# Separate value buffers for odd groups, value products one batch at a time, and a later weight load in a six-layer kernel

## The chip, the cores and the metric

The kernel runs on one core of one Trainium2 chip. The metric is the device time of one execution in microseconds. The core has five engines that run their own instruction lists in order and wait for each other through semaphores: TensorE (PE; its weight loads are listed apart as PEld), VectorE (DVE), ScalarE (ACT), GpSimd (POOL) and SyncE (SP), which only issues transfers here. Each of the first four executes what it is given in program order, so an instruction that waits holds back everything behind it on its engine.

## The reference

The input x has 16 batches of 128 tokens with 256 features. Six layers follow each other: a causal self attention with 16 heads of 16 and rotary embedding, in which each token uses one of two sets of weights (v or l), a cross attention to a context of 128 features with 16 heads of 8, a gated MLP with experts, a second cross attention, a feed-forward layer and two memory fusions. The part that the change touches, cut:

```python
x = rms_norm(hidden_states, ln_in_w)
mixed = jnp.where(vm, x @ v_qkv, x @ l_qkv)
q, k, v = jnp.split(mixed, 3, axis=-1)
q, k = apply_rotary(heads(q), heads(k), position_ids, l)
ctx = sdpa(q, k, heads(v), causal=True)
attn_out = jnp.where(vm, ctx @ v_dense, ctx @ l_dense)
hidden = residual + attn_out
# cross attention: q from rms_norm(hidden), k and v from the context, then its own dense product, added
```

## The kernel before

The tokens are worked in four groups (g = 0 to 3) of four batches (512 tokens). Each attention is one hand-written order over quads: a quad is four heads of one batch, so there are 16 quads to a group and 64 to the layer. `Attention` (its `tensor`, `scalar`, `vector` and `pool`) runs over n. At step n, PE computes the scores of quad n (L410), the value product of quad n - 5 (L424) and the transposes of quad n - 3 (L436). DVE computes the maxima of quad n (L479 in the self attention, L485 in the cross attention), the reciprocal of the sums of quad n - 1 (L492), and copies the transposed quad n - 3 out of PSUM (L504). ACT computes the four exponentials (L453). POOL multiplies by the reciprocals (L463). After every fourth quad `post` (L653) masks the gathered result of a batch on DVE.

Between these, `between(eng, n, slot)` puts other work into three slots of a step. With at = n mod 16, `front` prepares the next group while this one runs, `own` belongs to this group, and `back` finishes the previous group:

- ACT squares x at (0,0) (L258), DVE adds the two halves at (1,1) (L301), PE takes the mean at (2,0) (`mean`, L295), ACT takes the inverse root at (2,0) (L279, L281), DVE scales at (3,0) (L319), POOL masks at (4,0) and (5,0) (L837).
- PE projects queries and keys in steps 6 to 9 (`project`, L351). DVE rotates them (L744, L755, L756).
- They are split into three bf16 parts on ACT (`split.high`, L523, at (9,0) and (11,0); `split.middle`, L533) and DVE (L529, `split.low`, L537, at (11,0) and (13,0)). SP sends each part, as it is there, into the stacks that the scores read (`stack_rows`, L550): 24 transfers of 128 KB for a group of the self attention, 12 for one of the cross attention. At (15,2) PE waits for all of them before the first scores of the next group.
- PE computes the values of the next group in steps 12 and 14, two batches each (`values`, L351), into two banks. `take_values` copies a batch into `val`: batch 0 on DVE at (13,2) and batch 1 on ACT at (13,0) of the group before; batch 2 on ACT at (1,0) and batch 3 on DVE at (5,0) of the group itself (L771 on DVE, L769 on ACT). There is one `val`, so each copy also waits until the previous group has done its value products of that batch.
- PE multiplies the result of the previous group by the dense weights at (5,1) and (5,2) (`output`, L351), DVE adds it to x at (5,2) and (6,2) (L777).

What waits for `take_values` on PE: `values` of batch 2 waits for batches 0 and 1; `mean` at (2,0) waits for both batches on ACT; `output` waits for both on both engines, and for `post` of the fourth batch.

The cross attention that follows has its own block. SP there issues for g = 0 the context of group 0 (L1150), then `load_weights(eng, 2)` (L213), the weights of the MLP, three transfers of 1408 KB, and then the 12 stack transfers of group 0 (L550). Then comes the context of group 1, which PE needs in `project` at (4,0) of the cross attention.

## Time and profile before

| what | value |
|---|---|
| runs | 1293.45, 1303.57, 1298.2 us; median 1298.2 us |
| profiled execution | 1314.09 us, its span 1312.3 us |
| busy share of the span | PE 82%, PEld 52%, DVE 53%, ACT 47%, POOL 26% |
| mean granted TensorE clock | 0.895 |
| self attention, first scores to last product | 55.7 to about 319 us |
| cross attention, first scores | 347.9 us |

The profiled execution took 16 us longer than the median run. Its page gives the busy time and, in forty slices, the granted clock: it is 0.5 to 0.7 in the slices from about 328 to 525 us and 0.8 or more nearly everywhere else. A timeline lists instructions in order of time with the idle time ahead of them and what released them. A wait view adds up idle time by the pair of the waiting and the releasing instruction. A windows view gives busy time, clock and transfers in chosen stretches.

### The profile page before, as it was taken

Reading aid. Unit: us, or ns where it says so; the run is one execution under the profiler, and the core shown is the slowest. Engines: PE = TensorE matmul, PEld = TensorE weight load, DVE = VectorE, ACT = ScalarE, POOL = GpSimd, SP = SyncE. Lnnn points to the kernel's source line nnn. Section 1 sums busy time; section 2 is a strip of 40 time slices with the busy share of each in tenths; the row PEclk is TensorE's granted clock in tenths of the full one; section 3 lists DMA queues with packets and bytes.
Section 4 is the critical chain, followed back from the end, with each engine's and each line's share of the span. In section 5 each row is a group of like instructions: output and inputs, shape, how many; then the busy total and the mean of one; then the engine's idle time right before and its main releaser. Section 6 shows DMA issues by size and latency. Waiting matters only on the chain. (4 is left out here: it accounts for less than half of the span.)

```text
span 1312.3 us, 18537 instructions
## 1 busy us (share of the span) xinstructions
PE 1075.6 (82%) x5792; PEld 678.9 (52%) x5792; DVE 700.2 (53%) x2071; ACT 618.4 (47%) x2044; POOL 340.0 (26%) x279
## 2 busy tenths in 40 slices
PE   3577778777288999799999889898998888886885
PEld 1335344543154455578888335454545546675663
DVE  3457484765366676666453245636546624442664
ACT  1336263453365675634432255524435445533775
POOL 3033333234133344810110122312314230003210
PEclk9888898889567566999999899999999989888998
DMA  5203030302421010200000200000000000001001
GB/s 189 97 2 96 0 97 1 97 1 74 122 57 39 19 49 1 97 1 0 0 0 1 73 9 1 9 1 9 0 1 1 1 20 1 0 0 52 1 16 49
DMA packets 32743, 42.27 MB, mean 32 GB/s; under 512 B 2576, under 2 KB 27792, under 8 KB 32528
## 3 DMA queue, kind: packets, MB, share of 16 engines
q1 hardware_dynamic: 31808, 40.38, 9.6%
q8 instruction: 42, 0.69, 0.2%
q10 hardware_dynamic: 848, 0.83, 0.2%
q14 instruction: 45, 0.37, 0.1%
HBM read 20.23 MB, written 2.10 MB: 17 GB/s over the span
## 5 line engine op out<-in xcount | busy, mean ns | idle before, releaser
L463 POOL TENSOR_TENSOR p<-p,recip 128x512 f32<-128x512 f32 x192 | 209.0, 1089 | 534.1 <-DVE recip L492 534.1
L453 ACT ACTIVATE p<-masked,nmax 128x128 f32<-128x128 f32 x512 | 198.7, 389 | 241.2 <-DVE nmax L479 240.1
L504 DVE COPY pt<-pair 128x512 f32<-128x512 f32 x192 | 130.8, 682 | 150.5 <-PE pair L436 150.3
L436 PE MATMUL pair<-ident,p 128*128 128x128 f32 x768 | 143.3, 320 | 1.2 <-POOL p L463 0.4
L358 PE MATMUL pair<-hid_part,w_part 128*128 128x512 f32 x456 | 121.3, 407 | 11.3 <-DVE hid_part L1782 10.4
L436 PEld LDWEIGHTS pair<-ident,p 128*128 128x128 f32 x768 | 98.3, 160 | 58.7 <-issue 48.0
L453 ACT ACTIVATE p<-pair,nmax 128x128 f32<-128x128 f32 x256 | 90.7, 374 | 78.4 <-DVE nmax L485 74.5
L358 PE MATMUL pair<-xe,w_part 128*128 128x512 f32 x480 | 117.9, 396 | 3.4 <-DVE hid L1275 2.2
L424 PE MATMUL pair<-pt,val 128*32 128x128 f32 (+1 forms) x1536 | 101.1, 317 | 13.3 <-DVE pt L504 13.2
L358 PEld LDWEIGHTS pair<-hid_part,w_part 128*128 128x128 f32 x456 | 89.4, 197 | 32.3 <-issue 13.3
L358 PEld LDWEIGHTS pair<-xe,w_part 128*128 128x128 f32 x480 | 91.0, 190 | 24.8 <-DVE hid L1275 3.1
L453 ACT ACTIVATION_READ_ACCUMULATOR p<-masked,nmax 128x1 f32 x512 | 95.7, 187 | 0.0
L424 PEld LDWEIGHTS pair<-pt,val 128*32 128x32 f32 (+1 forms) x1536 | 50.4, 126 | 71.2 <-issue 48.5
L351 PE MATMUL pair<-norm_xn,weights_b 128*128 128x512 f32 x144 | 71.9, 639 | 8.5 <-DVE norm_xn L319 4.4
L479 DVE CUSTOM_DVE_ANT_0 masked<-pair,bias_row 128x128 f32<-128x128 f32 x256 | 58.8, 286 | 34.7 <-PE pair L410 34.6
L351 PE MATMUL pair<-xe,weights_a 128*128 128x512 f32 x128 | 61.3, 626 | 19.4 <-DVE rot_s L744 6.2
L358 PE MATMUL pair<-xn_part,w_part 128*128 128x512 f32 x240 | 65.2, 415 | 11.5 <-ACT w_part L1739 6.0
L479 DVE CUSTOM_DVE_ANT_0 masked<-pair,causal 128x128 f32<-128x128 f32 x256 | 58.5, 284 | 21.1 <-PE pair L410 21.1
L295 PE MATMUL pair<-norm_sq,mean_w 128*128 128x512 f32 x56 | 39.2, 803 | 35.3 <-DVE norm_sq L301 21.2
L2142 POOL TENSOR_TENSOR x_part<-x_t,x_part 128x1024 fp32r<-128x1024 f32 x8 | 18.8, 2354 | 173.0 <-ACT x_part L2055 173.0
L358 PEld LDWEIGHTS pair<-xn_part,w_part 128*128 128x128 f32 x240 | 47.4, 198 | 26.0 <-issue 16.0
L1534 PE MATMUL pair<-q,weights_b 128*128 128x512 f32 x128 | 57.8, 598 | 0.8 <-DVE q L1481 0.8
(199 smaller groups left out, 1737.7 us busy)
## 6 DMA issues: line engine op xcount, KB each, us to landing
weights_b<-parts SPq DMA_DIRECT2D x36, 128.0 KB
stack<-parts SPq DMA_DIRECT2D x36, 128.0 KB
q_stack<-parts SPq DMA_DIRECT2D x24, 128.0 KB
k_stack<-parts SPq DMA_DIRECT2D x24, 128.0 KB
weights_a<-parts SPq DMA_DIRECT2D x24, 128.0 KB
context<-in_ctx SPq DMA_DIRECT2D x8, 256.0 KB, 3.3
weights_a<-in_w SPq DMA_DIRECT2D x2, 1024.0 KB, 6.9
out_x<-x_t SPq DMA_DIRECT2D x4, 512.0 KB, 3.1
```

The costliest lines, as they stand in the source:

```text
L295: mm = eng.matmul(self.square_bank, mean_w[:], self.sq[:, c, :], start=c == 0, stop=c == chunks - 1)
L351: mm = eng.matmul(to, w, x, start=n == 0, stop=n == len(factors) - 1)
L358: mm = eng.matmul(to, w, x, start=start and n == 0, stop=stop and n == len(passes) - 1)
L424: mm = eng.matmul(self.place(bank[4 + u % 2], k, h), self.value(g, b, q, h), self.pt[:, k % self.depth, h, :], start=self.first(q), stop=True,
L436: mm = eng.transpose(t_pair[:, m % 2, h * SEQ:(h + 1) * SEQ], self.p[:, m % (TURN + 1), h, :], ident[:])
L453: e = eng.activation(self.p[:, n % (TURN + 1), h, :], src, ACT.Exp, bias=self.nmax[:, n % 2, h:h + 1], scale=scale, accum_out=self.sums[:, ...
L463: eng.tensor_tensor(self.p[:, m % (TURN + 1)], self.p[:, m % (TURN + 1)], self.recip[:, m % (TURN + 1)].unsqueeze(2).to_broadcast([P, QUAD ...
L479: eng.tensor_tensor_reduce(out=self.masked[:, n % 2, h, :], in0=s_pair[:, n % 2, h * SEQ:(h + 1) * SEQ], in1=self.mask(g, b), scale=-1.0, ...
L504: eng.tensor_copy(self.pt[:, m % self.depth].rearrange("p h k -> p (h k)"), t_pair[:, m % 2, :]).then_inc(s["pt_ready"].sem, 1)
L1534: mm = eng.matmul(bank[6 + m], w_o1[:, t, m * P:(m + 1) * P], q[g % 2][:, t, :], start=t == 0, stop=t == TILES - 1)
L2142: eng.tensor_tensor(x_parts[1][:], x(u), x_parts[0][:].bitcast(F32), ALU.subtract)\
```

## The change

It has four parts.

- Odd groups get a second value buffer made of unused room: the last 1024 columns of `weights_b` and `rest_mask` (`val_odd`). `take_values` then waits for the group before the last instead of the last one. Two memsets are added on POOL at the start.
- The value products go one batch a step, in steps 11 to 14, in alternating banks. `take_values` follows on DVE at (12,0) and (14,0) and on ACT at (13,0) and (15,0), all of it before the group starts.
- `output` moves from (5,1) and (5,2) to (5,0) and (5,2). The waits of PE for `take_values` at (15,2) go, the one at (8,0) moves to (3,0).
- In the cross attention `load_weights(eng, 2)` is issued after the 12 stack transfers of group 0 instead of ahead of them.

```diff
-            val = sb("val", [P, GROUP, HEADS // QUAD, QUAD, TILE], F32, own)
+            val_even = sb("val", [P, GROUP, HEADS // QUAD, QUAD, TILE], F32, own)
+            half_val = GROUP * HEADS * TILE // 2
+            val_odd = [weights_b[:, weights_b.shape[1] - half_val:], rest_mask[:].bitcast(F32)]
...
             def on_act(b):
-                return b in (1, 2)
...
+                return b % 2 == 1
+
+            def values(eng, g, b):
+                if b < 2:
+                    eng.wait_ge(s["rot_part"].sem, s["rot_part"].upto(g, 6 + 2 * b))
+                else:
+                    out_of = s["v_out_a"] if on_act(b) else s["v_out_d"]
+                    eng.wait_ge(out_of.sem, out_of.upto(g, 1))
+                product(eng, bank[6 + b % 2][:, 0:DIM], [(xe[:, e, c, b * SEQ:(b + 1) * SEQ], w_v[:, e, c, :])
...
-                    elif at in (12, 14):
-                        values(eng, g, at - 12)
+                    elif 11 <= at < 15:
+                        values(eng, g, at - 11)
                 elif (at, slot) == (15, 2):
                     eng.wait_ge(s["stacked"].sem, s["stacked"].upto(g, 4 * SLOTS))
-                    for out_of in (s["v_out_a"], s["v_out_d"]):
-                        eng.wait_ge(out_of.sem, out_of.upto(g, 1))
 
             def pe_own(eng, g, at, slot):
-                if (at, slot) == (8, 0):
+                if (at, slot) == (3, 0):
...
             def pe_back(eng, g, at, slot):
-                if at == 5 and slot > 0:
-                    output(eng, g, slot - 1)
+                if at == 5 and slot in (0, 2):
+                    output(eng, g, slot // 2)
...
-                if g:
-                    att.wait(eng, "ctx_ready", QUADS * (g - 1) + HEADS // QUAD * (b + 1))
+                if g >= 2:
+                    att.wait(eng, "ctx_ready", QUADS * (g - 1))
...
-                elif (at, slot) == (13, 2):
-                    take_values(eng, g, 0)
-
-            def dve_own(eng, g, at, slot):
-                if (at, slot) == (5, 0):
-                    take_values(eng, g, 3)
+                elif at in (12, 14) and slot == 0:
+                    take_values(eng, g, at - 12)
...
-                    if at == 13:
-                        take_values(eng, g, 1)
-
-            def act_own(eng, g, at, slot):
-                if (at, slot) == (1, 0):
-                    take_values(eng, g, 2)
+                    if at in (13, 15):
+                        take_values(eng, g, at - 12)
...
-                    step(eng.memset(val[:], 0.0))
+                    for some in [val_even[:]] + val_odd:
+                        step(eng.memset(some, 0.0))
...
                         eng.dma_start(context[:], a["ctx"][:, g * GT:(g + 1) * GT]).then_inc(s["ctx_loaded"].sem, 16)
-                        if g == 0:
-                            load_weights(eng, 2)
                         if g >= 2:
                             att.wait(eng, "scores_ready", QUADS * (g - 1))
                         for part in range(3):
                             split.part_there(eng, g, 0, part)
                             for i in range(2):
                                 stack_rows(eng, stack[g % 2][i], split.parts[0][:, :, i, :], i, part, 0, SLOTS)
+                        if g == 0:
+                            load_weights(eng, 2)
```

## Rows read from the trace of the kernel before

**Rows 1.** Waits (engine, line, waited for: us, times, longest), self attention, then cross attention.

```profile
PE pair L295 <- ACT val L769: 10.7, 4, 3.2
PE pair L351 <- ACT val L769: 10.5, 3, 3.5
PE pair L351 <- issue: 9.3, 3, 3.1
...
PE pair L410 <- DMA stack<-parts: 21.5, 1, 21.5
```

**Rows 2.** Timeline of PE and PEld (start, us, what, idle before), groups 1 to 3.

```profile
121.47 0.40 PE L410 MATMUL pair<-weights_b,weights_a 96*128 96x128 bf16 x4 [2.27 <-DMA weights_b<-parts]
...
126.80 1.13 PE L295 MATMUL pair<-norm_sq,mean_w 128*128 128x512 f32 x2 [1.20 <-ACT val L769]
...
133.27 0.43 PE L424 MATMUL pair<-pt,val 128*32 128x128 f32 x8 [1.84 <-DVE pt L504]
136.79 6.67 PE L351 MATMUL pair<-mixed,weights_a 128*128 128x512 f32 x8 [3.09 <-issue]
...
143.73 3.60 PE L351 MATMUL pair<-mixed,weights_a 128*128 128x512 f32 x8
...
191.09 0.23 PEld L410 LDWEIGHTS pair<-k_stack,q_stack 96*128 96x128 bf16 x4 [0.21 <-DMA k_stack<-parts]
...
208.28 5.07 PE L351 MATMUL pair<-mixed,weights_a 128*128 128x512 f32 x8 [3.09 <-issue]
...
262.20 0.23 PEld L410 LDWEIGHTS pair<-weights_b,weights_a 96*128 96x128 bf16 x4 [0.33 <-DMA weights_b<-parts]
...
278.70 5.37 PE L351 MATMUL pair<-mixed,weights_a 128*128 128x512 f32 x8 [3.09 <-issue]
```

**Rows 3.** Timeline of DVE and ACT, start of groups 1 and 2.

```profile
125.01 0.66 DVE L301 TENSOR_TENSOR norm_sq<-norm_sq 128x512 f32<-128x512 f32 x1
...
126.33 0.41 ACT L769 ACTIVATE val<-pair 128x128 f32<-128x128 f32 x2
...
130.44 2.17 DVE L319 SCALAR_TENSOR_TENSOR norm_xn<-x_t,scales,norm_rstd 128x512 f32<-128x512 f32 x2
...
134.06 0.72 DVE L653 TENSOR_TENSOR mixed<-pair,expert 128x256 f32<-128x256 f32 x2
...
136.24 0.45 DVE L771 COPY val<-pair 128x128 f32<-128x128 f32 x2
...
195.20 0.66 DVE L301 TENSOR_TENSOR norm_sq<-norm_sq 128x512 f32<-128x512 f32 x1
```

**Rows 4.** Issues of SP for group 2, then the window until its first scores.

```profile
168.96 9.01 SPq L550 DMA_DIRECT2D q_stack<-parts  x12
...
168.96:191.09 22.13, 16.36 (x127) 11.80 (x125) 16.79 (x68) 11.40 (x46) 6.98 (x5) 0.92 0.46 144
```

**Rows 5.** Start of the cross attention: timeline, and one window (clock, transfer share, GB/s last).

```profile
320.48 0.42 SPq L213 DMA_DIRECT2D weights_a<-in_gate  x1
...
326.31 11.45 SPq L550 DMA_DIRECT2D stack<-parts  x12
...
329.70 1.23 DVE L537 TENSOR_TENSOR parts<-res,parts 128x1024 bf16<-128x1024 f32 x1 [1.12 <-ACT parts L533]
...
332.00:334.00 2.00, 0.00 (x0) 0.00 (x0) 0.00 (x0) 0.00 (x0) 0.00 (x0) 0.50 1.08 343
...
347.91 1.03 PE L410 MATMUL pair<-stack 48*128 48x128 bf16 x8 [21.51 <-DMA stack<-parts]
...
362.23 1.91 PE L351 MATMUL pair<-context,weights_b 128*128 128x512 f32 x2
```

**Rows 6.** Timeline of POOL at the start of the kernel.

```profile
21.49 4.09 POOL L602 TENSOR_SCALAR mixed<-pt 128x1536 f32<-128x1536 int32 x1 [18.38 <-DVE p L881]
```

**Rows 7.** Windows: PE busy (count) first, granted clock third from the end.

```profile
376.00:397.00 21.00, 20.48 (x138) 11.79 (x136) 15.34 (x34) 14.49 (x76) 8.91 (x10) 0.50 0.26 64
191.10:195.90 4.80, 2.72 (x37) 1.92 (x36) 4.80 (x29) 4.80 (x22) 2.62 (x3) 1.00 0.00 0
```

More of the change, by code:

```diff
@@ L684, in on_act @@
             def on_act(b):
-                return b in (1, 2)
-            def values(eng, g, first):
-                if first == 0:
-                    eng.wait_ge(s["rot_part"].sem, s["rot_part"].upto(g, 8))
-                for b in (first, first + 1):
-                    if first:
-                        out_of = s["v_out_a"] if on_act(b) else s["v_out_d"]
-                        eng.wait_ge(out_of.sem, out_of.upto(g, 1))
-                    product(eng, bank[7 if on_act(b) else 6][:, 0:DIM], [(xe[:, e, c, b * SEQ:(b + 1) * SEQ], w_v[:, e, c, :])
-                                                             for e in range(2) for c in range(FC)])\
-                        .then_inc(s["v_ready"].sem, 1)
+                return b % 2 == 1
[6 more added lines that the diff above has]
+                product(eng, bank[6 + b % 2][:, 0:DIM], [(xe[:, e, c, b * SEQ:(b + 1) * SEQ], w_v[:, e, c, :])
+                                                         for e in range(2) for c in range(FC)])\
+                    .then_inc(s["v_ready"].sem, 1)
             def mean(eng, g, of=norm, group=None):
@@ L760, in take_values @@
                 eng.wait_ge(s["v_ready"].sem, s["v_ready"].upto(g, b + 1))
-                if g:
-                    att.wait(eng, "ctx_ready", QUADS * (g - 1) + HEADS // QUAD * (b + 1))
-                else:
-                    eng.wait_ge(s["setup_p"].sem, s["setup_p"].upto(0, 4))
-                src = bank[7 if on_act(b) else 6][:, 0:DIM].rearrange("p (c i s d) -> p s c i d", c=FC, i=QUAD, s=2)
+                if g >= 2:
+                    att.wait(eng, "ctx_ready", QUADS * (g - 1))
+                else:
+                    eng.wait_ge(s["setup_p"].sem, s["setup_p"].upto(0, 6))
+                src = bank[6 + b % 2][:, 0:DIM].rearrange("p (c i s d) -> p s c i d", c=FC, i=QUAD, s=2)
                 for half in range(2):
-                    to = val[:, b, half::2, :, half * HD0:(half + 1) * HD0]
+                    to = val(g, b)[:, half::2, :, half * HD0:(half + 1) * HD0]
                     if on_act(b):
@@ L945, in _ @@
                     first_front(eng, act_front, start=AFTER_NORM)
-                    att.scalar(eng, around(act_front, None, act_beyond, act_own))
+                    att.scalar(eng, around(act_front, None, act_beyond))
                 @block.vector
@@ L962, in _ @@
                     came(eng, "masks_in")
-                    att.vector(eng, around(dve_front, dve_back, dve_beyond, dve_own))
+                    att.vector(eng, around(dve_front, dve_back, dve_beyond))
                     for m in range(FC):
```

10 lines of the change are left out of this document (7 added, 3 removed).

## The prediction, made before the changed kernel was run

> **What bounds the kernel now.** I read the wait view first, for the two stages that the change touches. PE runs every product in one order, so a wait of PE is lost time unless something else would have held it there. [rows 1] name three waits in the self attention: `mean` waits for ACT's `take_values` (four times, 10.7 us), `values` of batch 2 does the same (10.5 us in three long ones), and an unnamed wait of 9.3 us. In the PE timeline [rows 2] that is the 3.09 us ahead of each `output`; the copy of batch 3 on DVE ends at 136.24 + 0.45 = 136.69 and `output` starts at 136.79 [rows 3], so it is `take_values` too. In the cross attention [rows 1] show one wait of 21.5 us for the stacks.
>
> Then I asked of each wait what comes next, with the timelines of DVE, ACT and SP. It matters most for `values`. SP sends the stacks of group 2 from 168.96 on, and the first scores of group 2 start at 191.09, released by the last transfer [rows 2, 4]. PE arrived there 0.21 us too early in group 2, 0.33 in group 3 and 2.27 in group 1 [rows 2]. So from the first stack transfer to the next group's first scores the transfers bound the kernel, and PE's stall for `values` lies beside them.
>
> **Value products batch by batch: 0 us.** The stall of 3.5 us sits inside that window. The transfers move 144 GB/s on average over it [rows 4] and nothing in the change makes the first part ready sooner or the parts smaller. PE will reach the stack wait about 3 us earlier and wait there. What is late next is the stacks. The bounds are 0 and, if the transfers were really paced by the parts, 3 us a group (two of three groups have no other slack). I take 0, because the issue of 12 transfers took 9.01 us without a break [rows 4]. The cost: in groups 2 and 3 PE now idles about 3 us right ahead of the new group, as it did 2.27 us in group 1. So I use group 1 of before as the pattern for the start of every group.
>
> **`mean` no longer waits.** It then waits for DVE's sum: 125.01 + 0.66 = 125.67 against a start at 126.80, so 1.1 us at most [rows 2, 3]. The sum of group 2 ends at 195.86, 4.8 us after its first scores [rows 2, 3]. In group 0 the four waits come to 10.7 us, but the sum again lies close behind: I estimate 0.8 us there, with 0 and 0.9 as bounds.
>
> **`output` no longer waits for DVE's copy.** It now needs `post` of the fourth batch, which ends at 134.06 + 0.65 = 134.7 in group 1 [rows 3]. `post` follows the scaling at 130.44, which follows `mean`. The copy that leaves ACT at (1,0) took 0.4 us [rows 3] ahead of the exponentials that precede the inverse root. With `mean` up to 1.1 us earlier and ACT 0.3 us freer, `post` ends between 133.6 and 134.6. Before, `output` started at 136.79. It has moved one slot forward, ahead of the value product of quad 16, which took 0.43 us [rows 2] and now comes behind; I take it off. In group 1 that saves 136.79 - 134.6 - 0.43 = 1.8 to 136.79 - 133.6 - 0.43 = 2.8, and I take 2.2.
>
> In groups 2 and 3 `output` started 208.28 - 191.09 = 17.2 and 278.70 - 262.20 = 16.5 us after the first scores; in group 1 only 136.79 - 121.47 = 15.3 [rows 2]. Through the pattern of group 1 it comes after 134.1 - 121.47 = 12.6, bounds 12.1 and 14.1 (the upper one if the sum is as late as in group 2 and the clock is low around `mean`). That saves 17.2 - 12.6 - 0.43 = 4.2 in group 2 (2.7 to 4.7) and 16.5 - 12.6 - 0.43 = 3.5 in group 3 (2.0 to 4.0).
>
> The rest of a group, from `output` to the first stack transfer, has the same instructions in the same order, and the transfers bound what follows. So the self attention gives 0.8 + 2.2 + 4.2 + 3.5 = 10.7 us, bounds 0 + 1.8 + 2.7 + 2.0 = 6.5 and 0.9 + 2.8 + 4.7 + 4.0 = 12.4.
>
> **Second value buffer, memsets, moved waits: 0 us.** The value products read other columns of the same memory with the same shapes. The two memsets come while POOL stands idle for 18.38 us until 21.49 [rows 6], and clear 2048 columns together; the operation on 1536 columns that ends the idle time took 4.09 us, so they fit. The copies at (12,0) on DVE come ahead of `split.low`, 0.45 us each; the last parts are then 0.45 us later in a queue that is behind anyway. If that cover were gone it would cost 0.45 us a group. The wait at (3,0) is met long before.
>
> **Weights behind the stacks.** Before, three weight transfers are issued from 320.48, and at 332 to 334 us the engines still move 343 GB/s at full share [rows 5]; from 334 the stacks move alone, and the first scores come at 347.91. The first 12 stack transfers could have gone from 326.31. The last part is ready at 329.70 + 1.23 = 330.9. Two bounds for their time: as long as they took behind the weights, 347.9 - 334 = 13.9 us, from 328 on (about 1.7 us after the issue), which ends at 341.9; or half of the 22.13 us that 24 such transfers took in group 2 [rows 4], 11.1 us from 326.31, which ends at 337.4. I take the middle, 339.6. The first scores come 8.3 us earlier, bounds 6.0 and 10.5. It isn't 21.5: most of that wait is the stacks themselves.
>
> What is late next is the context of group 1. SP issues it after the weights now. PE wants it 362.23 - 347.91 = 14.3 us after the first scores [rows 5], so at about 353.9. The weights took from about 321.9 to 334, 12.1 us [rows 5]; behind stacks that end at 339.6 they end at 351.7. So I cost this at 0, with a margin of 2 us.
>
> The Trainium skill (DMA: Bandwidth & Descriptors, section Queues, rings and completion order) says that each engine takes the descriptors of a queue in ring order. This trace agrees, since the stacks moved only after 334. By that rule the context can't overtake the weights, which gives the rival below; in the sum both come to 0.
>
> **Sum.** 10.7 + 8.3 = 19.0 us, bounds 6.5 + 6.0 = 12.5 and 12.4 + 10.5 = 22.9. Against the profiled 1314.1 us this is 1295.1. The median of the runs is 15.9 us lower, 1298.2, and the waits in question hardly scale with that, so I subtract from the median: 1279.2 us.
>
> **The rivals.**
>
> 1. *The context of group 1 stalls PE.* If the weights end as much later as they start later (334.0 instead of 320.5, so 13.5 us after the old end of all transfers at 347.9, 361.4), PE waits 7.5 us in `project`, and 0.8 us of the 8.3 are left. Then 1298.2 - 11.5 = 1286.7. For it: the same queue, and 4.2 MB ahead of it. Against it: the engines moved weights at twice the rate of the stacks [rows 4, 5]. Chance 0.10.
> 2. *The self attention gives little.* The freed time before `output` goes into another wait on DVE, which is fully busy in the first 4.8 us of group 2 [rows 7]. Then 1298.2 - 8.3 - 2 = 1287.9. Against it: DVE then stands idle behind `output`. Chance 0.15.
> 3. *More than I count.* `output` ran at a low clock after its wait: 6.67, 5.07 and 5.37 us against 3.60 for the second `output` product in group 1 [rows 2]. A shorter wait could keep the clock: 3.1 + 1.5 + 1.8 = 6.4 us more, 1272.8. Against it: 2.27 us of waiting was enough in group 1 (the quads behind it ran slower), and I leave about 2.8. Chance 0.15.
> 4. *Slower: the clock stays down.* The new waits for the stacks come right ahead of a stretch of small products. In the cross attention PE was busy 20.48 of 21 us and the granted clock stayed at 0.50, the lower of its two levels, 1.2 of 2.4 GHz [rows 7]. If that happened after the stack wait and lasted through the projections, five products would cost some 3.3 us more each, and eight quads up to 1.2 us each (PE worked 2.72 us on 37 matmuls at the full clock, 16 make a quad [rows 7]): about 22 us a group. In one group it is 1298.2 - 19 + 22 = 1301; from the second group on it decides, 1323. Against it: after the wait of 2.27 us in group 1 the clock was back for the second `output` product, 3.60 us, which follows longer waits [rows 2]. Chance 0.05.
>
> The Trainium skill (TensorE: Matmul & The Clock Gate, section Why this matters for your kernels) warns that idle gaps of PE bring the lower clock. The trace agrees in that 6.67 us follow on 3.09 us of waiting; how long the low level lasts here is the question of rival 4.
>
> **How the numbers follow.** The forecast has 0.55; its own range is 1298.2 - 22.9 = 1275.3 to 1298.2 - 12.5 = 1285.7. The range for 8 in 10 takes in rivals 1 and 2 and most of 3: 1269 to 1291 us. A difference of 1% (13 us) is about what a measurement of this kernel can tell from none; three runs spread by 10 us. Faster by over 1% means under 1285.2: nearly all of the forecast (0.48 of 0.55) and rival 3, 0.63. Within 1%: the rest of it and rivals 1 and 2, 0.32. Slower: 0.05.
>
> **What would show it.** In the changed profile, `mean` (L295) should have no wait for ACT's value copy and about 1 us less idle time. `output` should be released by `mixed` (L653) 12 to 14 us after the first scores of the group. The stack waits ahead of groups 2 and 3 should grow from 0.2 and 0.3 us to about 3, and the time from the first stack transfer to the first scores should stay at 22 to 25 us; if it fell, the first step is wrong. The stack wait of the cross attention should be about 13 us, and `project` there should show no wait for the context. A granted clock of 0.5 over the first projections of a group would be rival 4.

## The result, and the profile after

Over 20 runs of each kernel on the same chip, the medians are 1308.7 us before and 1295.1 us after. The ratio is 0.9925, with a 95% interval of 0.9901 to 0.9949: faster by 0.5 to 1.0%. It leaves out runs more than 1.5% above the fastest of their kernel, 9 of the 20 before and 1 of the 20 after, and the medians of those left are 1303.6 and 1295.1 us. So the gain is 8.5 us by these medians, 9.8 us by the ratio (0.0075 of 1303.6) and 13.6 us by the medians of all runs. A second measurement of the same changed kernel gave 0.9947 [0.9915, 0.9979], medians 1308.0 and 1294.7. The forecast was 1279.2 us, a gain of 19.0, with a range of 1269 to 1291. The time lies 4 us above the range, and 16 us above the forecast.

| | before | after |
|---|---|---|
| runs: lowest, median, highest of 20 | 1293.5, 1308.7, 1319.5 us | 1280.3, 1295.1, 1300.0 us |
| profiled execution | 1314.1 us | 1295.2 us |
| mean granted TensorE clock | 0.895 | 0.896 |

The wait view of PE after, first the self attention, then the start of the cross attention (engine, line, waited for: us, times, longest). The lines moved: `post` is L662 now, `take_values` L777 on DVE and L775 on ACT.

```profile
PE pair L351 <- DVE mixed L662: 11.3, 4, 3.7
PE pair L410 <- DMA k_stack<-parts: 10.2, 2, 6.9
PE pair L351 <- DVE weights_b L777: 8.3, 2, 4.3
PE pair L410 <- DMA weights_b<-parts: 7.4, 2, 4.5
PE pair L351 <- DVE val L777: 4.0, 1, 4.0
...
PE pair L410 <- DMA stack<-parts: 16.0, 1, 16.0
```

The waits of `mean` and `output` for the copies of the values, 10.7 and 9.3 us in [rows 1], are gone. In their place stands a wait of `output` for `post`, 11.3 us. The waits of `values` for the first copies stay: three, now for DVE, 8.3 and 4.0 us together (`val` in one group, the second buffer in `weights_b` in two), where they were 10.5 for ACT. The stack waits have grown, and the one of the cross attention has shrunk from 21.5 to 16.0 us.

The timeline of PE, DVE and ACT in groups 1 and 2 (start, us, what, idle before), which answers to [rows 2, 3]:

```profile
122.75 0.61 PE L410 MATMUL pair<-weights_b,weights_a 96*128 96x128 bf16 x4 [4.49 <-DMA weights_b<-parts]
126.56 0.66 DVE L301 TENSOR_TENSOR norm_sq<-norm_sq 128x512 f32<-128x512 f32 x1
127.37 1.11 PE L295 MATMUL pair<-norm_sq,mean_w 128*128 128x512 f32 x2
131.15 2.27 DVE L319 SCALAR_TENSOR_TENSOR norm_xn<-x_t,scales,norm_rstd 128x512 f32<-128x512 f32 x2
134.87 0.72 DVE L662 TENSOR_TENSOR mixed<-pair,expert 128x256 f32<-128x256 f32 x2
135.64 6.38 PE L351 MATMUL pair<-mixed,weights_a 128*128 128x512 f32 x8 [3.65 <-DVE mixed L662]
...
192.48 0.61 PE L410 MATMUL pair<-k_stack,q_stack 96*128 96x128 bf16 x4 [3.28 <-DMA k_stack<-parts]
197.10 2.04 PE L295 MATMUL pair<-norm_sq,mean_w 128*128 128x512 f32 x2
205.28 0.72 DVE L662 TENSOR_TENSOR mixed<-pair,expert 128x256 f32<-128x256 f32 x2
```

`mean` no longer waits in groups 1 to 3 (in group 0 it still waits 2.48 us, for DVE's sum instead of ACT's copy), and `output` starts 0.05 us after `post` has ended (134.87 + 0.72 = 135.59). It starts 12.9 us after the first scores of group 1, not 15.3, and 13.6 and 13.4 us after those of groups 2 and 3, not 17.2 and 16.5. Ahead of groups 2 and 3 PE idles 3.28 and 2.95 us for the stacks, where it idled 0.2 and 0.3.

### The profile page after: what moved, and what is told of

It reads as the page before. It is cut to its first block and busy times, and to the rows that moved or that the text cites. A ratio compares the mean times of both kernels' runs of the same rounds, so it can differ in the third digit from the quotient of the medians.

```text
span 1293.4 us, 18535 instructions
## 1 busy us (share of the span) xinstructions
PE 1070.2 (83%) x5792; PEld 675.4 (52%) x5792; DVE 701.3 (54%) x2071; ACT 619.3 (48%) x2044; POOL 341.4 (26%) x281
## 5 line engine op out<-in xcount | busy, mean ns | idle before, releaser
L436 PE MATMUL pair<-ident,p 128*128 128x128 f32 x768 | 139.7, 314 | 1.3 <-POOL p L463 0.4
L358 PE MATMUL pair<-hid_part,w_part 128*128 128x512 f32 x456 | 120.1, 404 | 11.3 <-DVE hid_part L1781 10.3
L436 PEld LDWEIGHTS pair<-ident,p 128*128 128x128 f32 x768 | 95.7, 157 | 56.5 <-issue 45.4
L358 PEld LDWEIGHTS pair<-hid_part,w_part 128*128 128x128 f32 x456 | 88.7, 196 | 32.0 <-issue 13.3
L424 PE MATMUL pair<-pt,val 128*32 128x128 f32 (+1 forms) x1280 | 84.9, 314 | 5.5 <-DVE pt L504 5.5
L351 PE MATMUL pair<-xe,weights_a 128*128 128x512 f32 x128 | 64.4, 653 | 20.1 <-DVE rot_s L750 6.2
L424 PEld LDWEIGHTS pair<-pt,val 128*32 128x32 f32 (+1 forms) x1280 | 44.9, 127 | 55.0 <-issue 42.2
L479 DVE CUSTOM_DVE_ANT_0 masked<-pair,causal 128x128 f32<-128x128 f32 x256 | 58.5, 285 | 27.2 <-PE pair L410 27.2
L295 PE MATMUL pair<-norm_sq,mean_w 128*128 128x512 f32 x56 | 42.1, 857 | 26.4 <-DVE norm_sq L301 23.1
L1260 ACT ACTIVATE hid_part<-hid 128x512 fp32r<-128x512 f32 x44 | 27.8, 632 | 67.1 <-DVE hid L1274 47.3
```

Of the source, the lines that this page charges most:

```text
L295: mm = eng.matmul(self.square_bank, mean_w[:], self.sq[:, c, :], start=c == 0, stop=c == chunks - 1)
L351: mm = eng.matmul(to, w, x, start=n == 0, stop=n == len(factors) - 1)
L358: mm = eng.matmul(to, w, x, start=start and n == 0, stop=stop and n == len(passes) - 1)
L424: mm = eng.matmul(self.place(bank[4 + u % 2], k, h), self.value(g, b, q, h), self.pt[:, k % self.depth, h, :], start=self.first(q), stop=True,
L436: mm = eng.transpose(t_pair[:, m % 2, h * SEQ:(h + 1) * SEQ], self.p[:, m % (TURN + 1), h, :], ident[:])
L479: eng.tensor_tensor_reduce(out=self.masked[:, n % 2, h, :], in0=s_pair[:, n % 2, h * SEQ:(h + 1) * SEQ], in1=self.mask(g, b), scale=-1.0, ...
```

## Where the time came from, and a ledger by stage

I cut every trace at the same landmarks. "Self" runs from the first scores of group 0 to the first projection of the cross attention, "gap" from there to the first cross scores, "cross" from those to SP's load of `in_wq` behind the cross attention, and "rest" is the remainder ahead and behind. "To output" is the mean time from the first scores to `output` in groups 1 to 3. "Stack time" is the mean from the first stack transfer's issue to the first scores, in those groups. All are differences of starts in the timelines, in us, of one profiled execution each.

| kernel | self | to output | stack time | gap | cross | rest |
|---|---|---|---|---|---|---|
| before | 264.5 | 16.3 | 23.5 | 27.6 | 179.7 | 840.4 |
| after | 257.9 | 13.3 | 24.4 | 21.8 | 173.8 | 839.9 |
| after, measured again | 257.7 | 13.4 | 23.7 | 21.2 | 179.5 | 836.0 |
| w_only | 265.9 | 16.8 | 23.6 | 21.4 | 179.1 | 840.9 |
| self_only | 261.3 | 13.2 | 24.5 | 27.5 | 163.1 | 836.1 |
| w_later | 258.1 | 12.8 | 24.1 | 20.3 | 162.5 | 835.9 |
| v_pairs | 254.9 | 13.0 | 23.9 | 21.7 | 179.2 | 840.7 |

The two stages that the change touches show it: self 264.5 and 265.9 without the value part, 254.9 to 261.3 with it (mean 258.0, a gain of 7; two later kernels with the same self attention, pe_busy and cross_fill, took 255.0 and 258.8); gap 27.6 and 27.5 without the moved weights, 20.3 to 21.8 with them (6 us). Together they make 13 us. That agrees with the 13.6 us between the medians of all runs and is more than the 9.8 us of the ratio, whose interval reaches to 12.9; with a scatter of some 3 us in the self attention, the ledger doesn't decide between them. The cross attention behind them, in which these kernels run the same instructions (but for the weight load that w_later moves into it), takes anything from 163 to 180 us. Its granted clock goes with it: 0.63 to 0.65 in the four traces of 179 to 180 us, 0.70 in the one of 173.8, 0.81 and 0.83 in w_later and self_only. That is the largest part of the spread, as large as the whole effect, so one execution can't price a part of this change by its total.

## Experiments

**Taking the change apart: the weights alone, the values alone.** Two kernels hold one half each.

```diff
w_only (before, with this)          self_only (after, with this)
-    if g == 0:                     +    if g == 0:
-        load_weights(eng, 2)       +        load_weights(eng, 2)
     ... 12 stack transfers              ... 12 stack transfers
+    if g == 0:                     -    if g == 0:
+        load_weights(eng, 2)       -        load_weights(eng, 2)
```

> The kernel before with one part of the change: the MLP weights are issued behind the 12 stack transfers of group 0 of the cross attention. Theory A (the gains of the two stages are separate): the time from the first stack issue to the first scores of the cross attention falls from 21.6 to about 16 us as in the changed kernel, and the kernel is 5 to 6 us faster (ratio 0.995 to 0.996), the self attention stays as it was. Theory B (part of the gap to the forecast is the clock of the cross attention, which starts differently): the cross attention from its first scores to its end also shortens from 179.7 to about 174 us, and the kernel is 11 to 12 us faster (ratio 0.991).

> The changed kernel with the MLP weights issued where they were before, ahead of the stacks. Theory A: the self attention gains its 5 to 8 us and nothing else, ratio 0.994 to 0.996, and the first scores of the cross attention wait 21 to 22 us again. Theory B (the self attention's part is swallowed by the stack transfers): ratio 0.998 or more, with first stack issue to first scores of the next group at 24 us in every group.

Measured: w_only 0.9973 [0.9935, 1.0012], self_only 0.9945 [0.9901, 0.9988]. The intervals overlap, that of w_only takes in 1, and the times alone tell no half from the other. The ledger does: the gap shrinks only where the weights move (27.6 to 21.4), and the time to `output` only where the values have two buffers (16.3 to 13.2). Neither half changes the other's column. The shorter cross stage of theory B did not come in w_only (179.1 us).

**The weights one group later.** If they cost anything behind the first stacks, moving them on shows it.

```diff
 after the 12 stack transfers of group g:
-                        if g == 0:
+                        if g == 1:
                             load_weights(eng, 2)
```

> The changed kernel with the MLP weights issued after the stacks of group 1 of the cross attention instead of group 0. Theory A (the weights share the engines with the last stack transfers): first stack issue to first scores falls from 16.1 us to 12.5 to 13.5 us, and the kernel is another 2.5 to 3.5 us faster than the changed one (ratio to before 0.990). Theory B (the 12 transfers alone need 16 us): it stays at 16 us and the ratio stays at 0.9925.

Measured: 0.9926 [0.9892, 0.9959], the same as after within the interval. In its trace the stacks of group 0 took 14.6 us from issue to first scores. Over all traces it is 14.6 to 15.2 us in the four kernels with the later weights (mean 14.9), and 15.5 to 16.1 in the eleven with the weights right behind (mean 15.8). The windows of after show the overlap (duration, busy time and count of PE, PEld, DVE, ACT, POOL, then clock, transfer share, GB/s):

```profile
320.64:328.50 7.86, 0.10 (x1) 0.00 (x0) 4.54 (x6) 1.06 (x1) 1.53 (x1) 0.58 0.45 120
328.50:336.75 8.25, 0.00 (x1) 0.01 (x1) 0.00 (x0) 0.00 (x0) 0.00 (x0) 0.50 0.97 276
```

The weights are issued at 328.5, the last stack transfer just before. From then on the engines are full, and the first scores come only at 336.75. So transfers of the same queue that are issued later still slow the tail of the earlier ones, by about 0.9 us here. That is less than the 2.5 to 3.5 us that were expected. The rest is the stacks' own: in w_later 7.85 us of issue and 6.76 us until the last one has landed and its semaphore has released PE.

**The order of the value products alone.** The second buffer stays, but the products go two at a time again, at 12 and 14.

```diff
-                    elif 11 <= at < 15:
-                        values(eng, g, at - 11)
+                    elif at in (12, 14):
+                        values(eng, g, at - 12)      # both batches of the pair
...                                            # copies at (13,0), (13,2), (15,0), (15,2)
```

> The changed kernel, but with the value products again two batches at a time in steps 12 and 14, and their copies at (13,0), (13,2), (15,0) and (15,2), still ahead of the group. Theory A (the transfers of the stacks bound the time from the first stack issue to the next group's scores): no difference to the changed kernel, ratio to before 0.9925, the stall of PE for the value copies is back at 3.5 us a group and the stack waits shrink to 0 to 2 us. Theory B (batch by batch is worth something of its own): 2 us or more slower than the changed kernel.

Measured: 0.9926 [0.9884, 0.9968], against 0.9925 for after. The batch-by-batch order is worth nothing that these runs can show: their interval is about 5 us to either side, and the self attention was 3 us shorter without it. PE still stalls 3.5 to 4.3 us a group for the first value copies, in either order, and the stacks end later still: behind the stall PE waits for them, 3.0 to 4.5 us in after and 0.3 to 1.3 us in v_pairs.

**What bounds the stacks: the queue that issues them.** The key transfers go from ACT's queue, in the cross attention too. The code is cut.

```diff
+            def keys_out(eng, g, part):            # on ACT, at steps 11, 12, 14
+                split.part_there(eng, g, 1, part)
+                for half in range(2):
+                    stack_rows(eng, k_stack[g % 2], split.parts[1][:, :, half, :], 1, part, half * SLOTS, 2 * SLOTS)
...
-                        for i, stack in enumerate((q_stack, k_stack)):
+                        for i, stack in enumerate((q_stack,)):
```

> The changed kernel with the key stacks issued from ACT's queue (self and cross attention), the query stacks from SP's as before. Theory A (one queue works its transfers off at about 150 GB/s with the engines half busy, and this bounds first stack issue to next scores): with two queues the transfers overlap, the 24 to 25 us in the self attention fall to about 20 to 21, where PE's own work ends, and the 16 us in the cross attention to 11 to 13; less 7 us of issue time on ACT a group, part of which is exposed, the kernel is 5 to 12 us faster than the changed one (ratio to before 0.983 to 0.989). Theory B (the engines or the memory side bound the rate, whatever the queue): the times stay at 24 and 16 us, and ACT's issues make the kernel 5 us or more slower than the changed one.

Measured: 1.0008 [0.9971, 1.0045], about 0.8% slower than after by the ratios. The median was 1314.5 us, where the second measurement of after, on the same chip, had 1294.7. ACT spent 4.1 to 4.4 us on issuing six transfers, and its own work (exponentials, splits) came that much later; groups took 74 us. The last key transfers left late (issue to first scores 25.7 to 27.2 us), so this run doesn't tell a limit of one queue from one of the engines. It shows what an issue costs on a busy engine: 0.7 us each.

**What bounds the stacks: bytes.** Two kernels move half the bytes in groups 2 and 3 of the self attention, one by sending half of the partitions, one by sending half of the columns of each. Both leave out part of the data, so their scores are not those of the reference. The code is cut.

```diff
# for g >= 2, else as before
half_rows  +eng.dma_start(stack[first + slot:first + slot + 3 * step + 1:step, :, :], parts[0:P // 2, part])
half_cols  +eng.dma_start(stack[first + slot::step, :, 0:GT // 2], parts[:, part, 0:GT // 2])
```

> The changed kernel, but for groups 2 and 3 of the self attention each stack transfer sends only half of its rows (64 KB); the rest of the stacks keeps old values, so that part of the scores is not computed from this group. Theory A (the transfers bound): first stack issue to next scores falls from 24.5 and 23.8 us to the 20 to 21 us of PE's own work in these two groups, and the stack waits of 3.3 and 3.0 us there vanish; in group 1 it stays at 25. Theory B (PE's work or the parts bound it): the times stay within 1 us of 24.

> As with half of the rows, but each stack transfer of groups 2 and 3 sends half of the columns of all rows (64 KB in twice as many pieces of 512 bytes instead of half as many of 1 KB); the rest keeps old values, so that part is not computed from this group. If the number of pieces sets the time of the transfers, the stack waits stay at 3 us; if the bytes do, they vanish as with half of the rows.

Measured, one run each: 1286.98 and 1290.97 us, where the kernel before had a median of 1315.9 beside them; a single run says little. The windows from the first stack transfer of group 2 to the next scores, after, then half_rows, then half_cols:

```profile
168.02:192.48 24.46, 17.18 (x128) 12.42 (x125) 18.34 (x75) 13.35 (x55) 8.02 (x6) 0.86 0.44 130
```

```profile
165.00:188.00 23.00, 16.14 (x120) 11.74 (x116) 17.89 (x75) 13.35 (x55) 8.02 (x6) 0.84 0.24 70
```

```profile
165.00:184.00 19.00, 15.01 (x107) 10.92 (x108) 16.00 (x64) 11.28 (x45) 6.79 (x5) 0.82 0.32 85
```

With half the partitions the rate halves (130 to 70 GB/s), the share of the 16 engines halves (0.44 to 0.24), and the time in group 2 stays: 24.1 us from issue to scores against 24.5. With half the columns it is 20.5 and 21.0 us in groups 2 and 3. That looks like a limit by the bytes that each engine in use has to move, but other traces speak against reading so much from it. Group 3 of half_rows took only 20.6 us, and whole transfers have done the same: 20.7 us in group 3 of pe_busy below, and 21.3 and 20.7 us in groups 2 and 3 of best. Group 3 of pe_busy, then of half_rows:

```profile
234.47:255.20 20.73, 16.46 (x127) 11.81 (x124) 17.24 (x70) 11.46 (x46) 6.99 (x5) 0.84 0.48 153
```

```profile
234.60:255.24 20.64, 15.69 (x127) 11.52 (x125) 17.97 (x75) 12.18 (x50) 7.08 (x6) 0.92 0.24 78
```

What differs between the short and the long ones is a tail. In group 2 of after the engines' share is near 0.55 until 4.5 us before the scores and 0.18 from there on; in group 3 of pe_busy it is near 0.55 until 1.2 us before them. The tail comes in most groups, in the kernel before too, and what brings it was not tested. With half the columns it came in neither of two groups, which is too few to call the bytes the cause. What the pair does show is that half the partitions take as long as whole transfers, with a tail (24.1 and 24.5 us) and without (20.6 and 20.7), at half the share. The Trainium skill (DMA: Bandwidth & Descriptors, Queues, rings and completion order) says that one copy is split over up to 16 rings of its row, one to an engine, and not always over all 16. The steady share of 0.55, and of 0.27 with half the partitions, agrees with fewer than 16 at work; no trace here shows the engines one by one. What is next is close: SP's issue of the 24 transfers takes 17.3 us in after and in half_cols alike (there from 164.85 to 182.12, of 20.5).

half_cols shows something else, and so does group 3 of pe_busy. PE's wait for the stacks was gone, yet `output` came 15.6 and 15.5 us after the first scores, not 13.3: DVE was behind, and `post` with it. "To output" and "stack time" sum to 39.8 us a group before, 37.7 after, 36.4 in half_cols (groups 2 and 3) and 36.2 in that group of pe_busy. PE, DVE and the transfers reach the end of a group within 1 to 2 us of each other here, when the tail stays away. Whoever shortens one of them gets that much and no more.

**Is the slow stretch of the cross attention set by the wait before it?** PE stays busy through the end of the stack wait with 17 products whose result nobody reads.

```diff
+                    for _ in range(17):
+                        eng.matmul(s_pair[:, 0, :], mean_w[:], x_t[:, 0, 0:GT], start=True, stop=True, skip_group_check=True)
                     pe_front(eng, 0, 15, 2)
```

> The changed kernel with 17 matmuls of 128 by 512 that nothing reads, on PE during its wait for the first stacks of the cross attention (about 15 us at the full clock). Theory A (the clock that the cross attention gets depends on what PE did before it, and this makes the 163 to 179 us of that stage): the granted clock is 1.00 in the first 10 us instead of 0.50, and the stage takes 160 to 165 us; ratio to before 0.985. Theory B (it is chance, or set by what comes in the stage): the stage takes 174 to 179 us again after a first group that is 3 us faster, ratio 0.990 to 0.9925.

Measured: 0.9845 [0.9792, 0.9898], just below the interval of after (0.9901 to 0.9949). But the runs of before beside it had a median of 1315.9 us, 7 to 11 us above those of the other measurements. On the same chip the second measurement of after had a median of 1294.7 us, and pe_busy 1292.4. The cross stage took 170.2 us, within the 163 to 180 of the kernels without these products. Its windows around the first scores, which start at 332.44:

```profile
332.00:335.00 3.00, 0.62 (x8) 0.45 (x8) 1.29 (x2) 1.40 (x9) 0.00 (x0) 1.00 1.02 419
335.00:338.00 3.00, 1.19 (x5) 0.72 (x6) 1.83 (x4) 2.76 (x13) 1.22 (x2) 0.68 1.04 373
338.00:341.00 3.00, 3.00 (x13) 1.30 (x12) 1.04 (x3) 2.88 (x13) 1.19 (x2) 0.50 0.90 296
...
362.00:365.00 3.00, 3.00 (x25) 1.80 (x28) 2.00 (x5) 1.90 (x12) 1.13 (x2) 0.50 0.69 160
```

The stage begins at the full clock, and the clock is down to 0.50 within 6 us, in which PE was busy 1.8 us only. It is at 1.00 once more from 347 to 353, and at 0.50 from 356 to 374 with PE busy nearly all of the time. So the wait ahead of the stage isn't what keeps it low: the full clock of the start is lost within the first quads. A small gain isn't excluded.

**Is it set by what PE does in the stretch?** One dense bf16 product per quad, ahead of the transposes, its result overwritten by them. Nothing else differs from after.

```diff
+                    if self.fill:                  # only in the first cross attention
+                        eng.matmul(t_pair[:, m % 2, :], ident[:].bitcast(BF16)[:, 0:P], expert[:, 0, 0:GT],
+                                   start=True, stop=True, skip_group_check=True)
```

> The changed kernel with one more bf16 matmul of 128 by 512 (about 0.2 us at the full clock) in every step of both cross attentions and the self attention that pass the flag: it is set for the first cross attention alone; nothing reads the result. Theory A (the first cross attention takes 163 to 180 us because its small products leave PE at the lower clock, and a dense product in each quad brings it up): the granted clock of that stage is over 0.9 instead of 0.65 to 0.8, the stage takes 150 to 160 us, and the spread of the runs shrinks. Theory B (PE is bound by its work there and the clock stays low): 64 more products at the low clock make the stage 15 to 27 us longer.

Measured: 0.9819 [0.9779, 0.9859]; after had 0.9925 and 0.9947. The kernel does more and is about 1% faster. Windows of 30 us from the first cross scores on, after:

```profile
336.75:366.75 30.00, 22.89 (x138) 12.72 (x139) 18.45 (x34) 20.07 (x89) 9.65 (x10) 0.61 0.38 127
366.75:396.75 30.00, 28.64 (x168) 14.61 (x167) 18.12 (x39) 18.22 (x91) 11.59 (x11) 0.50 0.14 34
396.75:426.75 30.00, 26.71 (x229) 15.50 (x222) 23.04 (x51) 20.99 (x101) 12.50 (x12) 0.73 0.23 63
```

and with the products (the group first, over the whole run):

```profile
L437 PE MATMUL pair<-expert,ident 128*128 128x512 bf16 x64 | 25.9, 405 | 0.0
...
336.08:366.08 30.00, 22.18 (x181) 12.81 (x182) 20.87 (x41) 22.42 (x103) 11.31 (x11) 0.85 0.43 142
366.08:396.08 30.00, 24.28 (x211) 12.99 (x213) 19.93 (x45) 21.68 (x104) 12.64 (x13) 0.94 0.10 24
396.08:426.08 30.00, 22.93 (x218) 13.28 (x219) 25.28 (x53) 21.38 (x105) 13.24 (x13) 0.94 0.22 63
```

From 366.75 on, PE of after was busy 28.64 of 30 us at 0.50 of its clock; with 64 more products, 25.9 us of added work, it was less busy, at 0.94. The stage took 159.4 us, at a clock of 0.92, instead of 173.8 and 179.5. Without the products it isn't always that slow: w_later had 162.5 us at 0.81 and self_only 163.1 at 0.83. But those, with 0.81 in k_act, are the best clocks of the 16 traces without them, which go down to 0.63; with them it was 0.92 here and 0.89 in best2_fill below, and the mean clock of the whole kernel lay within 0.926 to 0.930 in all six runs. The Trainium skill (TensorE: Matmul & The Clock Gate, Why this matters for your kernels) ties a drop of the clock to idle gaps. This trace shows more: PE nearly without gaps can stay at the low level, and added dense products lift it. Whether they must be that large, or any added work would do, wasn't tried.

**Getting `output` earlier.** Three kernels look for the limit behind `post`. out_late puts `output` back at (5,1) and (5,2), so that the value product of quad 16 fills some of the wait. scale_late moves DVE's scaling behind `post`, for PE's sake: (3,0) to (4,2), POOL's masks to (5,0) and (6,0) from group 2 on. scale_late2 is the same with both masks at (5,0).

```diff
out_late     -if at == 5 and slot in (0, 2):      +if at == 5 and slot > 0:
scale_late   -elif (at, slot) == (3, 0):          +elif (at, slot) == ((4, 2) if g >= 2 else (3, 0)):
scale_late2  +for e in ((0, 1) if both else (at - 4,)):   # both masks at (5,0)
```

> The changed kernel with the dense products of the previous group back in slots (5,1) and (5,2). Theory A (at (5,0) PE waits 3.4 to 3.7 us for the mask operation of DVE, and the value product of 0.43 us fits into that wait): the product starts at the same time, 12.9 to 13.6 us after the first scores, and each of three groups is 0.4 us shorter, 1.3 us in all. Theory B (the earlier slot is part of the gain): the product starts later than 13.6 us and the kernel is 1 us or more slower.

> The changed kernel with DVE's scaling of the next group (2.2 us) moved from (3,0) to (4,2), behind the mask operation that releases the dense product, and POOL's masking one step later, for groups 2, 3 and the norm after them. Theory A (the scaling is what is late ahead of the dense product now): the dense product starts 2 us sooner, 11 to 11.6 us after the first scores in all three groups, and the kernel is 4 to 6 us faster than the changed one. Theory B (the time comes back in the stack transfers or in the projections, which then wait for POOL): first scores to first scores stays within 1 us of 69 us.

> The late scaling again, but with both of POOL's masking operations at (5,0), so that the second no longer waits behind the multiply of quad 5. Theory A (the late scaling was right, and only the second mask, 4.4 us late for the projections, gave the time back): the dense product starts 10.5 to 11.5 us after the first scores and runs at the full clock, the projection follows it without a wait of more than 1 us, and a group is 4 us shorter than in the changed kernel (about 65 us); ratio to before 0.982 to 0.986. Theory B (the stack transfers or the clock take it back): groups stay at 68 to 70 us.

Measured: out_late 0.9909 [0.9871, 0.9947], scale_late 0.9939 [0.9895, 0.9982], scale_late2 0.9883 [0.9844, 0.9922]. out_late differs from after by less than the intervals; its wait fell from 3.65 to 0.97 us and the product still ran at the low clock, 6.35 us. scale_late was expected to be 4 to 6 us faster and was not. In scale_late `output` came 10.7, 10.7 and 10.5 us after the scores, at the full clock in groups 1 and 3 (5.40 us in group 2):

```profile
132.37 3.70 PE L351 MATMUL pair<-mixed,weights_a 128*128 128x512 f32 x8 [1.49 <-DVE mixed L662]
...
145.03 6.16 PE L351 MATMUL pair<-xe,weights_a 128*128 128x512 f32 x8 [4.36 <-issue]
```

And the gain was gone 8 us later: the projection waited 4.36 us, since POOL's second mask came behind the multiplication of quad 5, which waits for a reciprocal. From `output` to the next first stack transfer 37 us passed, not 32. With both masks ahead of it (scale_late2) that is 29.8 us, and a group takes 64.8 us instead of 68.0:

```profile
131.99 3.70 PE L351 MATMUL pair<-mixed,weights_a 128*128 128x512 f32 x8 [1.30 <-DVE mixed L662]
...
136.47 3.60 PE L351 MATMUL pair<-mixed,weights_a 128*128 128x512 f32 x8
```

**Put together.** best is scale_late with w_later, best2 is scale_late2 with out_late and w_later, best2_fill is best2 with the products of cross_fill.

```diff
best        scale_late  + if g == 1: load_weights(eng, 2)
best2       scale_late2 + if g == 1: load_weights(eng, 2) + output at (5,1), (5,2)
best2_fill  best2       + fill=True
```

> The same with the MLP weights behind the stacks of group 1 of the cross attention. If the two gains are independent it is 1.3 to 1.5 us faster than the kernel with the late scaling alone (14.6 us instead of 16 from first stack issue to first scores); ratio to before 0.983 to 0.988.

> Late scaling with both masks at (5,0), the dense products one slot later again, and the MLP weights behind the stacks of group 1. If the three are independent: 4 us a group from the first, up to 0.4 us a group from the second where PE still waits there, 1.3 us from the third; ratio to before 0.979 to 0.984.

> The same with the additional matmul in every step of the first cross attention. If theory A of the clock holds, this is 15 us or more faster than without and the fastest kernel, ratio 0.968 to 0.975; if theory B holds it is slower than the changed kernel.

Measured: 0.9943 [0.9902, 0.9984], 0.9812 [0.9760, 0.9864] and 0.9698 [0.9660, 0.9736]. best2_fill took 1263.6 us (1259.2 to 1265.1) where before took 1305.2 beside it, 3% faster than before; by the ratios, 0.9698 and 0.9925, it is 2.3% faster than after. Against best2, the same kernel without the products, with 1275.4 us, the products are worth 11.8 us. Its groups took 65 us and its cross stage 160.4. Its six runs lie within 6 us of each other. best, which still has the late mask, gained nothing over after.

> The changed kernel itself once more, to have it on the same chip as the next three and as a second measurement of the change. Theory A (the change is worth the 13 us by which the touched stages are shorter in the profiles): ratio to before 0.988 to 0.992. Theory B (it is worth less, the profiles mislead): 0.993 or more. In both the stage of the cross attention from its first scores takes anything from 163 to 180 us by its clock.

This second measurement of after stood beside out_late, scale_late and best. Its ratio, 0.9947 [0.9915, 0.9979], lies on the side of theory B, less than the 13 us of the profiles, but the interval takes in 0.992. The medians of all runs, 1308.0 and 1294.7 us, are 13.3 us apart. The runs leave it open.

## Why the prediction was wrong

**The base failed, by 5.4 to 10.5 of the 16 us.** The step is "so I subtract from the median". It took 1298.2 us, the median of three runs. The median of 20, these three among them, is 1308.7; that of the 11 which the ratio counts is 1303.6. By the first, 10.5 us of the miss are the base and 5.4 are missing gain, by the second it is the other way round. The step treated the profiled 1314.1 us as an outlier. It was a fourth run, and it lay where many do: 9 of the 20 are above 1313. The text even gave the page's clock in the cross attention, 0.5 to 0.7, and had no term for it. In the second measurement the runs of before show what it is worth: 1294.1 us at a mean clock of 0.920, 1304.9 at 0.902, 1316.3 at 0.891. Only one execution of before has a trace; that its spread lies mostly in the cross attention is read from the kernels that share this stage. The range had nothing for where the base lies. With the same gain of 19.0 taken off 1308.7, the forecast would have been 1289.7 and the miss 5.4 us.

**The gain failed too: 8.5 to 13.6 us and not 19.0.** By the ledger 3.7 us of the 10.7 for the self attention and 2.3 of the 8.3 for the weights did not come. In the trace of after alone the 10.7 became 6.6: 0.6 less in group 0, 2.1 less ahead of `output` and 1.4 lost again in the rest of the groups. The next paragraphs take the terms one by one.

**`mean` and `output`: right in mechanism, too large by 2 us.** The forecast had `output` 12.6 us after the first scores, bounds 12.1 and 14.1. It was 12.9, 13.6 and 13.4. The saving of 15.3, 17.2 and 16.5 us to these, less the 0.43 us of the value product, is 2.0, 3.2 and 2.6 us, where the terms were 2.2, 4.2 and 3.5. (The end of `post` was read as 134.06 + 0.65; the row has 0.72, which changes nothing.) The named upper bound, a low clock around `mean`, is what groups 2 and 3 had: `mean` took 2.04 us in group 2, 1.11 in group 1. `mean` of group 0 started 0.75 us earlier after its first scores (61.91 - 57.06 against 61.34 - 55.74), and group 0 gave 0.2 us from its first scores to the first transfer for group 1 (40.8 to 40.6), within 0 to 0.9.

**The rest of a group was put at nothing, since it "has the same instructions in the same order": here 1.4 us went back.** To `output` after gained 9.1 us over three groups, 7.8 without the value product that now comes behind, and 0.2 in group 0, but the self attention only 6.6. From the traces: +0.2 in group 0, +9.1 to `output`, -1.0 between `output` and the next first transfer (0.9 of it that value product, in two groups), -2.9 in the stack times of groups 1 to 3 (70.4 to 73.3 us), +1.2 at the end of group 3. The stack times scatter by as much among kernels with the same transfers (20.7 to 25.0 us), and w_only and v_pairs differ in them by 0.4 us a group only, so I can't say that the change made them longer. They are long where the transfers end in a tail of some 4 us and short where they don't, with the same transfers, and the cause of that stays open. half_cols shows that each group has several nearly equal bounds. The mean gain over the five kernels, 7 us against 10.7, lies near the low bound of 6.5.

**Value products one batch at a time, 0 us: right within the noise.** v_pairs has the same ratio as after. The stack waits of 3.28 and 2.95 us ahead of groups 2 and 3 were foreseen as "about 3".

**Weights behind the stacks: right in mechanism, 6 us and not 8.3.** The middle of two bounds was taken, 13.3 us from issue to first scores, and 15.5 to 16.1 were measured, past the upper bound of 15.6 (341.9 - 326.31) in nine of the eleven traces. The upper bound came from the stacks' own time behind the weights. What it left out is that the weights now run beside the tail of the stacks (0.9 us by the kernels with later weights). The half of 22.13 us was the wrong row for the lower bound: the last transfer's landing doesn't halve with the count, and even alone the stacks took 14.6.

**The rivals.** Rival 1, a stall for the context of group 1, did not come: it was issued at 330.07, and `project` has no wait for it at 351.07. Rival 2, little from the self attention, was half right: `output` does wait for DVE, 3.4 to 3.7 us, but the group gained 2 us and more. Rival 3, `output` at the full clock, did not come (6.38, 5.31 and 5.20 us for the first product). It came in scale_late2, where the wait was 1.30 us: 3.70 us. A short wait wasn't enough for it, though: 0.97 us in out_late, and 6.35 us. Rival 4, a clock that stays low through the projections after the stack wait, did not come either. A low clock lay in the other stage, where no change was, and hid in the base. Its price of 22 us a group was also mis-added: five products at 3.3 us and eight quads at 1.2 make 26.

**The chances.** The ratio is under 1 by 0.75%, within 1%: the case with 0.32. Faster by over 1% had 0.63, mostly because 19 us were asked of the change and it gave 8.5 to 13.6. The edge is close: by the medians of all runs it was 1.04% faster.

## What to carry to other kernels

Take the base from all executions that are known, the profiled one too, and let the range hold their spread: a stage whose granted clock differs from one execution to the next moves the total by more than most edits. Price a change by landmarks of its own stages, in several traces, before the totals are asked. Where two or three engines reach the end of a group together, a wait that is removed from one is paid out only down to the next, so look two steps behind the product that comes earlier (here `post` on DVE, then a mask on POOL). And a busy engine at a low clock is a finding: added dense work in it can shorten the stage.

## What the runs showed of the hardware

- PE busy for 28.64 of 30 us, with small products, stayed at a granted clock of 0.50. With one 128x512 bf16 product a quad, 0.41 us each, the clock in the same place was 0.94 with PE busy 24.28 us. The stage took 159.4 and 160.4 us at 0.92 and 0.89, where 16 traces without the products had 163 to 180 us at 0.83 to 0.63. Seventeen products ahead of the stage held the full clock only for the first 3 to 6 us of it.
- The same instructions got a granted clock of 0.63 to 0.83 in that stage from one kernel to the next, and executions of one program took 1294 to 1316 us at mean clocks of 0.920 to 0.891.
- Transfers issued later on the same queue slowed the last ones before them, by about 0.9 us, with the engines' share at 0.97 of their time.
- Stack transfers of half the partitions took as long as whole ones, at half the rate (24.1 and 24.5 us at 70 and 130 GB/s; 20.6 and 20.7 us at 78 and 153). With half the columns it was 20.5 and 21.0 us. Whole transfers take 20.7 to 25.0 us, with or without a tail of some 4 us.
- An issue from ACT's queue cost about 0.7 us of ACT each.
